# One attention stage of a vision tower rewritten: scores made a second time in transposed form, six interleaved steps instead of four

**Profiler page.** How to read it: one execution, slowest core, us unless ns; L and a number is a source line. 1 busy time by engine, 2 the same in 40 slices (tenths; PEclk the granted TensorE clock), 3 DMA queues, 4 the chain that set the end, 5 groups by cost and what they waited for, 6 DMA issues and landing times. The chain is left out here.

```text
span 13186.5 us, 222369 instructions
## 1 busy us (share of the span) xinstructions
PE 9732.2 (74%) x57147; PEld 7062.7 (54%) x57147; DVE 8510.0 (65%) x23353; ACT 6379.8 (48%) x17692; POOL 5733.6 (43%) x7208
## 2 busy tenths in 40 slices
PE   6666666666666788888888788888878888782663
PEld 3455555555555566666666555555555555671442
DVE  8788888888888566666666577777753333337613
ACT  1444554455444466666666555555543333441521
POOL 3444444444444222222222488888871111110274
PEclk9788888888888788888888899999986666785697
DMA  2000000000000000000000000000000000010133
GB/s 80 3 3 3 3 3 3 3 3 3 3 3 3 7 4 4 4 4 3 4 4 4 3 0 0 0 0 0 0 1 0 0 0 0 22 52 0 22 55 94
DMA packets 104174, 131.53 MB, mean 10 GB/s; under 512 B 15015, under 2 KB 89255, under 8 KB 103975
## 3 DMA queue, kind: packets, MB, share of 16 engines
q1 hardware_dynamic: 71255, 95.15, 2.3%
q0 software_dynamic: 30976, 24.53, 1.3%
q10 hardware_dynamic: 1872, 11.08, 0.2%
HBM read 73.34 MB, written 57.36 MB: 10 GB/s over the span
## 5 line engine op out<-in xcount | busy, mean ns | idle before, releaser
L671 DVE TENSOR_TENSOR_SCAN mam_dB<-mam_dA,mam_dB 128x1360 f32<-128x1360 f32 x512 | 1623.0, 3189 | 29.6 <-DVE mam_dB L660 29.2
L590 ACT ACTIVATE mam_dA<-mam_delta,mam_A 128x338 f32<-128x338 f32 x2048 | 1010.4, 569 | 541.8 <-PE mam_py L520 540.6
L520 PE MATMUL mam_py<-mam_dA,ident 128*128 128x338 f32 x4096 | 1267.9, 455 | 0.0
L437 POOL TENSOR_TENSOR mam_dA<-mam_dB,mam_brow 128x1014 f32<-128x1014 f32 x256 | 552.7, 2159 | 1341.9 <-DVE mam_dB L671 1306.5
L520 PEld LDWEIGHTS mam_py<-mam_dA,ident 128*128 128x128 f32 x4096 | 739.1, 190 | 322.4 <-issue 30.6
L476 PE MATMUL mam_pa<-mam_u_,mam_wdt 128*128 128x169 f32 x1024 | 335.5, 508 | 703.2 <-DVE mam_u_ L628 703.2
L922 ACT ACTIVATE atth_ex<-atth_psc,atth_mx 105x169 f32<-105x169 f32 (+1 forms) x1536 | 597.8, 397 | 476.3 <-DVE atth_mx L951 293.1
L583 ACT ACTIVATE mam_brow<-mam_pb 128x507 f32<-128x507 f32 x512 | 298.9, 584 | 1085.0 <-PE mam_pb L491 1085.0
L1510 ACT ACTIVATE top_ex<-top_psc,top_nm 128x169 f32<-128x169 f32 (+1 forms) x1408 | 494.7, 398 | 666.5 <-POOL top_nm L1385 666.5
L1587 DVE MAX8 top_m<-top_psc 128x8 f32<-128x169 f32 (+1 forms) x1408 | 413.4, 331 | 620.6 <-POOL top_ex L1399 605.4
L1392 POOL TENSOR_SCALAR top_left<-top_left 128x338 f32<-128x338 f32 (+1 forms) x768 | 763.8, 995 | 61.5 <-DVE top_left L1599 1.4
(11 more groups left out here) (433 smaller groups left out, 27679.1 us busy)
## 6 DMA issues: line engine op xcount, KB each, us to landing
tok_xo<-in_xoff SPq DMA_DIRECT2D x64, 196.0 KB, 2.4
moe_table<-gt_rows SPq DMA_DIRECT2D x13, 936.0 KB, 3.7
tok_xb<-in_xbase SPq DMA_DIRECT2D x64, 169.0 KB, 2.3
mamba_out<-mam_mo SPq DMA_DIRECT2D x128, 84.5 KB, 1.8
att_mo<-mamba_out SPq DMA_DIRECT2D x128, 84.5 KB, 1.9
moe_acc<-gt_accs SPq DMA_DIRECT2D x13, 832.0 KB, 3.7
ln_x<-moe_acc SPq DMA_DIRECT2D x13, 832.0 KB, 6.4
out<-ln_y ACTq DMA_DIRECT2D x13, 832.0 KB, 6.6
```

The lines of the kernel that those rows point to most:

```text
L437: nc.gpsimd.tensor_tensor(dA[:, :, n0:n0 + n, 1:LT], dB[:, :, n0:n0 + n, 1:LT], across(brow[:, u, 0:n, :], 1, HALF), ALU.mult).then_inc(ai ...
L520: last = nc.tensor.matmul(py[:, 0:HALF, :], c.ident[:, :], dA[:, :, n_, 1:LT], start=(n_ == 0), stop=(n_ == S - 1))
L590: nc.scalar.activation(dA[:, :, n, 1:LT], delta[:, s], ACT.Exp, scale=A[:, n:n + 1]).then_inc(das["da"], 1)
L671: last = nc.vector.tensor_tensor_scan(flat(dB), flat(dA), flat(dB), 0.0, ALU.mult, ALU.add)
```

**Timings so far.**

| | before |
|---|---|
| time, median of three runs | 13190.53 us |
| profiled execution: its time / its span | 13188.31 us / 13186.5 us |
| TensorE (PE) busy, share of the span | 9732.2 us, 74% |
| VectorE (DVE) busy | 8510.0 us, 65% |
| ScalarE (ACT) busy | 6379.8 us, 48% |
| GpSimd (POOL) busy | 5733.6 us, 43% |
| mean granted TensorE clock, as a share of 2.4 GHz | 0.823 |

**Task.**

```python
# per image: x is 169 x 128, mamba_out was made by the stage before
x = x + mamba_out
xn = layer_norm(x, norm2_g, norm2_b)
Q, K, V = (xn @ w + b for each of wq, wk, wv)              # 8 heads of 16
w = softmax(Q K^T / 4, axis=-1)                            # per head 169 x 169
attn_out = layer_norm((w V) @ wo_w + wo_b + xn, attn_ln_g, attn_ln_b)
x = x + attn_out
g = sigmoid(concat([mamba_out, attn_out]) @ gate_w + gate_b)
x = x + g * mamba_out + (1 - g) * attn_out
x = x + gelu(layer_norm(x, norm3_g, norm3_b) @ ffn_w1 + ffn_b1) @ ffn_w2 + ffn_b2
h = layer_norm(h + x)                                      # h is the stage's input
```

**Modification.** The stage is written anew. What it computes stays the same.

- Scores are made with queries on the partitions only for their maxima (four groups, each with two heads, in four PSUM banks; two groups on different rows of the array alternate). The maxima are turned by TensorE into spare rows of the query operand (`qt`), where a row of -1 in the key operand takes them off. A second product then gives scores with keys on the partitions and the maximum already subtracted; one Exp per group of 507 columns makes weights that go to the product with V as they are.
- The sums come from a product with ones; the division follows after it (Ln, Exp with scale -1, one multiplication).
- Norms: the centring is folded into matrices (`cent` = identity minus average), gains and biases into weights ahead of the loop. The gate is a Tanh, with its constants folded into further matrices.
- Six steps of the loop instead of four, by `drive_stages`.

```diff
+def drive_stages(c, steps, stages, before_loop=None):
+
+    N = c.N
+    ends = N + stages - 1
+    first = stages + 1 if stages % 2 == 0 else stages
+
+    def turn(i, odd):
+        weave(*(steps(i - k, (odd + k) % 2, k) for k in range(stages) if not isinstance(i, int) or 1 <= i - k <= N))
+    for i in range(1, first):
+        turn(i, i % 2)
+    if before_loop is not None:
+        before_loop()
+    yield first
+    for i in range(N + 1, ends + 1):
+        turn(i, i % 2)
+
...
-        STEP = 3.07
...
+                def group(j):
+                    return slice(32 * j, 32 * j + 32)
+
+                def scores(m, s, pair):
+                    for n in pair:
+                        pe.wait_ge(u["ex"], u.now(m, n) - 4)
+                    for x in range(2):
+                        for n in pair:
+                            nc.tensor.matmul(sc[n][:, x * NT:x * NT + NT], qm[group(n), x, 0:P], kk[group(n), s, x, 0:NT], start=True, stop=True)
+                    for x in range(2):
+                        for n in pair:
+                            last = nc.tensor.matmul(sc[n][64 * x:64 * x + 64, 2 * NT:T3], qm[group(n), x, P:W], kk[group(n), s, x, 0:NT],
+                                                    start=True, stop=True)
+                    last.then_inc(u["s"], 2)
+
+                def turned_scores(m, s, pair):
+                    if pair[0] == 0:
+                        old(pe, f["gelu"], m * 2 - 4)
+                    for x in range(2):
+                        for n in pair:
+                            nc.tensor.matmul(sc[n][:, x * NT:x * NT + NT], kk[group(n), s, x, 0:P], qt[group(n), x, :], start=True, stop=True)
+                    for x in range(2):
+                        for n in pair:
+                            last = nc.tensor.matmul(sc[n][64 * x:64 * x + 64, 2 * NT:T3], kk[group(n), s, x, P:W], qt[group(n), x, :],
+                                                    start=True, stop=True)
+                    last.then_inc(u["t"], 2)
+
+                def steps(m, s, k):
+                    if k == 0:
+                        yield 11.3
+                        pe.wait_ge(r["x1"], m + 1)
+                        pe.wait_ge(r["mt"], m)
+                        nc.tensor.matmul(pp[:, 0:NT], cent[:, :], x1[:, :], start=True, stop=True).then_inc(r["xc"], 1)
+                        yield 13.4
+                        pe.wait_ge(r["sq"], m + 1)
+                        nc.tensor.matmul(pp[:, 256:256 + NT], c.avg[:, :], sq[:, :], start=True, stop=True).then_inc(r["var"], 1)
+                    if k == 1:
+                        yield 1.5
+                        pe.wait_ge(r["xn"], m + 1)
+                        nc.tensor.matmul(pp[:, 0:NT], wq[:, :], xn[:, s, :], start=True, stop=True)
+                        nc.tensor.matmul(pp[:, 256:256 + NT], wk[:, :], xn[:, s, :], start=True, stop=True).then_inc(r["qk"], 1)
+                        yield 3.6
+                        pe.wait_ge(r["q"], m + 1)
+                        scores(m, s, (0, 1))
+                        yield 4.5
+                        nc.tensor.matmul(pp[:, 0:P], xn[:, s, 0:P], wv[:, :], start=True, stop=True)
+                        for x in range(2):
+                            last = nc.tensor.matmul(pp[64 * x:64 * x + KHI, P:2 * P], xn[:, s, P:], wv[:, :], start=True, stop=True)
+                        last.then_inc(r["v"], 1)
+                        yield 5.1
+                        scores(m, s, (2, 3))
+                        yield 8.8
+                        pe.wait_ge(u["max"], u.now(m, 3))
+                        pe.wait_ge(r["vkept"], m + 1)
+                        for x in range(2):
+                            nc.tensor.transpose(ppx[:, x, 0:P], mx[:, x * (D + 16):x * (D + 16) + P], c.ident[:, :])
+                        for x in range(2):
+                            last = nc.tensor.matmul(ppx[:, x, P:W], mx[:, 2 * D + 16 * x:2 * D + 16 * x + P], c.ident[:, 64 * x:64 * x + 64],
+                                                    start=True, stop=True)
+                        last.then_inc(r["turned"], 1)
+                    if k == 2:
+                        yield 0.5
+                        pe.wait_ge(r["mt"], m + 1)
+                        turned_scores(m, s, (0, 1))
+                        yield 2.4
+                        turned_scores(m, s, (2, 3))
+                        yield 6.2
+                        pe.wait_ge(u["ex"], u.now(m, 3))
+                        pe.wait_ge(r["vkept"], m + 1)
+                        pe.wait_ge(r["at"], m)
+                        for z in range(2):
+                            for x in range(3):
+                                for j in range(4):
+                                    if x < 2:
+                                        keys, v = ex[:, 3 * j + x, :], vlo[:, s, x * P + 32 * j:x * P + 32 * j + 32]
+                                        one = ones_lo[:, x, :]
+                                    else:
+                                        keys, v, one = ex[:, 3 * j + 2, :], vhi[:, s, group(j)], ones_hi[:, :]
+                                    last = nc.tensor.matmul(po[group(j), z, 0:NT], one if z else v, keys, start=(x == 0), stop=(x == 2))
+                        last.then_inc(r["pv"], 1)
+                    if k == 3:
+                        yield 0.0
+                        pe.wait_ge(r["at"], m + 1)
+                        pe.wait_ge(r["tanh"], m)
+                        nc.tensor.matmul(fa[:, 0:NT], wo[:, :], at[:, :], start=True, stop=False)
+                        nc.tensor.matmul(fa[:, 0:NT], cx[:, :], xn[:, s, :], start=False, stop=True).then_inc(r["wo"], 1)
+                        yield 1.3
+                        pe.wait_ge(r["osq"], m + 1)
+                        nc.tensor.matmul(fa[:, 256:256 + NT], c.avg[:, :], osq[:, :], start=True, stop=True).then_inc(r["ovar"], 1)
+                        yield 3.7
+                        pe.wait_ge(r["aor"], m + 1)
+                        pe.wait_ge(r[f"mb{s}"], m * 8 + (24 if s else 16))
+                        nc.tensor.matmul(fa[:, 0:NT], wg[:, 0, :], mb[:, s, :], start=True, stop=False)
+                        nc.tensor.matmul(fa[:, 0:NT], wg[:, 1, :], aor[:, :], start=False, stop=True).then_inc(r["gate"], 1)
+                        yield 11.2
+                        pe.wait_ge(r["gd"], m + 1)
+                        pe.wait_ge(r["sum"], m + 1)
+                        old(pe, r["hs"], m - 1)
+                        nc.tensor.matmul(fb[:, 0:NT], cent[:, :], H(m), start=True, stop=False)
+                        nc.tensor.matmul(fb[:, 0:NT], cent15[:, :], sm[:, s, :], start=False, stop=False)
+                        nc.tensor.matmul(fb[:, 0:NT], cent05[:, :], gd[:, s, :], start=False, stop=True).then_inc(r["xc3"], 1)
+                        yield 13.3
+                        pe.wait_ge(r["sq3"], m + 1)
+                        nc.tensor.matmul(fb[:, 256:256 + NT], c.avg[:, :], sq3[:, :], start=True, stop=True).then_inc(r["var3"], 1)
+                    if k == 4:
+                        yield 7.8
+                        pe.wait_ge(r["xn3"], m + 1)
+                        past = isinstance(m, int) and m + 3 > N
+                        pe.wait_ge(u["max"], u.now(N if past else m + 3, 1))
+                        if past:
+                            pe.wait_ge(u["ex"], u.now(min(m + 2, N), 1))
+                        for n in range(2):
+                            for a in range(2):
+                                q = 2 * n + a
+                                last = nc.tensor.matmul(sc[n][:, a * NT:a * NT + NT], w1[:, q * P:(q + 1) * P], xn3[:, :], start=True, stop=True)
+                            last.then_inc(f["f1"], 1)
+                    if k == 5:
+                        yield 0.6
+                        pe.wait_ge(f["gelu"], f.now(m, 1))
+                        pe.wait_ge(r["hs"], m)
+                        if not isinstance(m, int) or m < N:
+                            pe.wait_ge(r["xn3"], m + 2)
+                        nc.tensor.matmul(fb[:, 0:NT], cent2[:, :], H(m), start=True, stop=False)
+                        nc.tensor.matmul(fb[:, 0:NT], cent15[:, :], sm[:, s, :], start=False, stop=False)
+                        nc.tensor.matmul(fb[:, 0:NT], cent05[:, :], gd[:, s, :], start=False, stop=False)
+                        for q in range(F4):
+                            last = nc.tensor.matmul(fb[:, 0:NT], w2[:, q, :], act1[:, q, :], start=False, stop=(q == F4 - 1))
+                        last.then_inc(r["f2"], 1)
+                        yield 4.2
+                        pe.wait_ge(r["zsq"], m + 1)
+                        nc.tensor.matmul(fb[:, 256:256 + NT], c.avg[:, :], zsq[:, :], start=True, stop=True).then_inc(r["zvar"], 1)
+                for first in drive_stages(c, steps, STAGES):
+                    with pe.Fori(first, N, 2) as i:
```

(189 more changed lines are left out.)

228 lines of the change are left out of this document (82 added, 146 removed).

**Outcome.** The edit saved 2.2% of the run time.

The kernel after takes 12903.8 us (median of four runs, 12900.7 to 12907.6), against 13191.0 us before: a ratio of 0.9782 (95% interval 0.9765 to 0.9799), 287 us less. 830 us less had been forecast; the time lies 224 us above the upper end of the range.

What follows compares the result with a forecast made beforehand. TensorE was taken to pace the stage: 15.1 us of work with some stalls at a clock near 0.95 gives 17.2 us per turn; 133 turns make 2290 us, 830 less, so 12360 us, range 12120 to 12680.

Steps and rivals of the forecast that it cites:

- the 8 and 11 that were forecast: Per image in the stage: VectorE falls from 14.5 us to about 8, ScalarE from 15.0 to about 11.
- with some stalls left in a fixed order: TensorE in the new stage: some stalls remain beside its work, giving 17.2 us per turn at a clock near 0.95.
- 15.1 us of work: TensorE's own work per image after the change if two row groups of scores run side by side; 19.6 us if not.
- The price of four products with 32 output columns: TensorE: four products with 32 output columns each take 0.42 us together, read from the profile before.
- The 32 score products: TensorE's scores after the change: 9.0 us one by one, 4.5 us if two row groups run side by side.
- A clock near 0.95, since idle gaps shrink: TensorE's granted clock in the stage, an estimate: from 0.86 before to near 0.95, because idle gaps shrink.
- The rival that they don't overlap: Score products don't overlap, ring waits between them, clock near 0.8: 24.5 us per turn, about 13330 us; chance of slower 0.04.
- The ring through the shared bank: Projections' bank, one turn: centring, variance, root, queries and keys, scores, maxima, turning; 13 to 14 us, just below TensorE's work.

**Why the prediction was wrong.**

**The direction and the pacing engine were right.** The forecast was that TensorE's work stays about as it is, that the waits between its products shrink, and that a turn (one image's worth of work on every engine) is set by TensorE. Dummy products in its two long waits made the stage faster in spite of more work (12760.5 us), while a ScalarE with a quarter less to do changed nothing (12908.7 us against 12903.8). VectorE went from 14.5 to 7.3 us per turn and ScalarE from 15.0 to 10.5, close to the 8 and 11 that were forecast. For ScalarE a further cut was worth nothing; for VectorE no run tells what the smaller amount of work was worth apart from the waits that went with it.

**The main cause of the measured outcome.** The time that TensorE loses between its products fell, at full clock, from about 9.8 us per turn to 6.4. Its work hardly changed: by its weight loads it is 12.2 us per image in the old form (13.7 with 1.5 us of dummies, in a turn of 22.0 us) and 13.1 us in the new (in a turn of 19.5). By the busy time of the products, which contains latency, it is about 17.7 and 16.5 us. What went is seen in the waits of the old form's weight loads, 5200 to 6400 us, 50 turns:

```profile
PEld atth_pt L864 <- DVE atth_ex L992: 146.0, 201, 1.8
PEld att_fb L1165 <- ACT att_act L1211: 59.5, 50, 1.2
```

2.9 us per turn stood ahead of the turning, in four places, until VectorE had divided the exponentials by their sum (the longest 1.8 us; the short ones may hold a gap of the kind told of below); the new form doesn't have this step. 1.2 us were a wait for the Gelus ahead of the second MLP product. Together 22.0 us became 19.4 us per turn at full clock. The lower clock costs about the same in both: at least 1.9 us before (23.9 less 22.0, which is an upper bound) and 2.2 after (21.6 less 19.4). The mean turn thus fell by 2.3 us (23.9 to 21.6), which over 127 turns is the 295 us measured between the first and the last image, and 287 in the whole. The new score groups and the six interleaved steps came in together; no run takes one back alone, so how the gain divides between them stays open.

**The step that failed: "with some stalls left in a fixed order".** The forecast added 15.1 us of work and, by its own figures, 1.2 us of stalls to 16.3 us per turn at full clock (17.2 times 0.95). Measured are 13.1 and 6.4 us, 19.4 to 19.5 in all. The stalls were put five times too low, the work 2 us too high, and the sum 3.1 us too low. The stalls are of three kinds:

- Two waits of 1.3 and 1.5 us in which TensorE has nothing else in its order. With the Tanh moved ahead of the Gelus alone, the first is gone, a full-clock turn takes 18.0 instead of 19.4 us, and the kernel 12617.7 us. This one place in ScalarE's order, with the clock that rose by it, is 286 of the 544 us between the forecast and the measured time.
- A wait of 0.9 us for the masked keys or for the Exp, ahead of the scores that serve the maxima.
- Twelve gaps of 0.12 to 0.27 us, 2.4 us in all, each where the weights change their rows or columns, with a semaphore to wait for or without. The rows of before had them too ("0.27 <-issue"), but they were not put into the sum as gaps.

The work came out too high for two reasons. The price of four products with 32 output columns, 0.42 us, was read from a start to the next start and held one such gap of 0.27; in the new order, where 24 of them follow each other, four take 0.28 us, and all 24 1.6 us instead of 2.5. The 32 score products have 3.2 us of weight loads, not 4.5; but counted with the gap behind each batch they take 4.9 us, so that part of the split between work and stalls is a matter of counting.

**"A clock near 0.95, since idle gaps shrink" failed too.** It was 0.90, against 0.86. In the forecast the clock costs 0.9 us per turn, in the trace 2.2 (21.6 less 19.4). The runs don't settle what makes it fall. Dummies in both long waits raised it to 0.95; with the Tanh early it was 0.94, and dummies in the remaining wait left it there; without the first scores and the maxima, with three waits of 1.0 to 1.2 us per turn but 16 products fewer, it was 0.97. With dummies in both waits it once fell after 20 us in which no product waited longer than 0.69 us. Idle stretches of this length alone don't explain that, and another reason was not isolated.

**The score products did overlap.** Two groups on different rows of the array: four products of 128 output rows take 0.77 us from one batch to the next, of which 0.19 is the gap between two shapes, so 0.15 us each, against 0.28 for products one by one. The Trainium skill, "TensorE: Matmul & The Clock Gate", section "Part 3: Packing small matmuls — row/col tiling", says that products on different row groups run side by side; the trace agrees. The rival that they don't overlap and a turn takes 24.5 us falls with that. Making the scores twice is still the dearest item that a run took out of the new form: without the first scores and the maxima the kernel took 12423.6 us (one run), 480 us less, in part by the clock (0.97 against 0.90).

**The ring through the shared bank**, from the centring through the scores and maxima to their turning (13 to 14 us by the forecast's estimate), was not what set the turn: when the Tanh came early, all of the 1.4 us was gained.

**What to carry to other kernels.**

When a rewrite leaves the pacing engine's work as it is, the gain is what goes from its waits. So walk through its order in the new code once, and ask at each wait what the engine has ahead of it and how late the last releaser is; a quarter less work on ScalarE, which was off the path, gained nothing here. Look at where an engine off the path holds a short operation behind a long one: one Tanh behind four Gelus cost as much as the whole rewrite gained (286 and 287 us). When a price is read from start to start, see whether a gap is in it, and count the gaps, 0.12 to 0.27 us each here, as a term of the sum: a new order can have more or fewer of them.

**What the runs showed of the hardware.**

Work added to waits can make a kernel faster: eight products more per image, 143 us less. Behind products of one shape a product with its semaphore satisfied followed without a gap; at a change of the weights' shape the new form shows gaps of 0.12 to 0.27 us, with a wait or without. The granted clock changed between its two levels from turn to turn in a pattern of few turns (19.4, 21.4, 24.6 or 25.5, up to 28.7 us) in the new form, while in the old form every turn had the same share of it, 23.9 us each; six dummy products broke that into turns of 22.0 us (clock 1.00) and 27.5 us (0.75), and a mean over a stage hides it.
